# Wide products of a constant on TensorE, twice a piece, in a gated delta-rule scan

**Profile.** One profiled execution on the slowest core, in us unless ns is written; L12 is line 12 of the kernel. 1 busy time (PEld: TensorE's weight loads), 2 busy tenths in 40 slices (PEclk: granted clock), 3 DMA queues, 4 the chain that ended last, 5 costly groups with the idle time before them and its releaser, 6 DMA issues. The chain is left out here.

```text
span 4494.8 us, 220692 instructions
## 1 busy us (share of the span) xinstructions
PE 3667.2 (82%) x96612; PEld 2632.9 (59%) x96612; DVE 2478.8 (55%) x4413; ACT 1930.0 (43%) x4724; POOL 643.9 (14%) x321
## 2 busy tenths in 40 slices
PE   5999399998228899999999989888888888876454
PEld 2444144443227787777777877777776777665222
DVE  3555334343596575575665676876876877000333
ACT  3666255554213434434434434555454544332342
POOL 3666345464200000000000000000000000000000
PEclk9999699999555555555555556999898988766677
DMA  2333323232334344443444544655655654222221
GB/s 73 115 115 116 121 74 117 95 114 95 128 122 159 127 160 141 141 159 136 150 148 141 168 144 140 194 177 174 192 175 161 192 171 134 81 76 58 82 81 41
DMA packets 341577, 582.85 MB, mean 130 GB/s; under 512 B 96612, under 2 KB 182544, under 8 KB 341329
## 3 DMA queue, kind: packets, MB, share of 16 engines
q1 hardware_dynamic: 338261, 574.66, 39.0%
q10 hardware_dynamic: 3068, 5.59, 0.3%
HBM read 278.86 MB, written 267.74 MB: 122 GB/s over the span
## 5 line engine op out<-in xcount | busy, mean ns | idle before, releaser
L1198 PE MATMUL c_psP<-c_scur,c_mb 64*32 64x32 f32 (+1 forms) x24832 | 933.4, 216 | 226.5 <-ACT c_scur L933 158.4
L933 ACT ACTIVATE c_scur<-c_psP 128x64 f32<-128x64 f32 x2047 | 453.9, 222 | 1347.5 <-PE c_psP L1198 1298.0
L1198 PEld LDWEIGHTS c_psP<-c_scur,c_mb 64*32 64x32 f32 (+1 forms) x24832 | 679.9, 120 | 366.9 <-issue 264.4
L1218 PE MATMUL c_psD<-c_lqx,c_rr 32*32 32x32 f32 (+1 forms) x16384 | 511.5, 233 | 190.6 <-DVEq L1103 171.9
L1251 PEld LDWEIGHTS c_psM<-c_ysb,c_ld 32*64 32x64 f32 x16384 | 477.9, 184 | 131.8 <-issue 71.8
L1218 PEld LDWEIGHTS c_psD<-c_lqx,c_rr 32*32 32x32 f32 x16384 | 391.7, 131 | 246.8 <-issue 204.8
L1251 PE MATMUL c_psM<-c_ysb,c_ld 32*64 32x32 f32 (+1 forms) x16384 | 523.3, 265 | 0.3
L1218 PE MATMUL c_psC<-c_lqx,c_r 32*32 32x16 f32 (+1 forms) x16384 | 471.7, 203 | 4.2 <-issue 4.2
L771 DVE TENSOR_TENSOR c_tmp<-c_tl 128x120 f32<-128x120 f32 (+14 forms) x480 | 408.1, 850 | 56.2 <-DVE c_rec L1122 42.1
L913 POOL COPY c_save<-c_save 128x64 f32<-128x64 f32 x34 | 13.5, 398 | 2963.4 <-ACTq L940 2960.6
L1218 PEld LDWEIGHTS c_psC<-c_lqx,c_r 32*32 32x32 f32 x16384 | 423.4, 138 | 5.2 <-issue 4.8
(11 more groups left out here) (284 smaller groups left out, 5784.9 us busy)
## 6 DMA issues: line engine op xcount, KB each, us to landing
lv_scr<-c_lv SPq DMA_DIRECT2D x128, 512.0 KB, 5.8
c_ld<-lv_scr SPq DMA_DIRECT2D x128, 512.0 KB
rec_scr<-c_rec SPq DMA_DIRECT2D x128, 384.0 KB, 4.2
c_rc<-rec_scr SPq DMA_DIRECT2D x128, 384.0 KB, 3.6
c_src<-src_scr SPq DMA_DIRECT2D x64, 656.0 KB, 6.1
c_src<-src_scr SPq DMA_DIRECT2D x64, 528.0 KB, 5.9
c_tt<-c_ttr SPq DMA_DIRECT2D x128, 256.0 KB, 2.7
gq_scr<-c_gq SPq DMA_DIRECT2D x64, 384.0 KB, 7.0
```

The lines of the kernel that those rows point to most:

```text
L933: act.activation(scur[:, (k + 1) % 2], psP[:, 0:2 * HD], ACT.Copy).then_inc(s_done, 1)
L1198: last = nc.tensor.matmul(psP[side.start:side.start + w, y:y + HD], mb[side, k, h // 2, m0:m0 + w], scur[side, k % 2, h // 2 * HD:(h // 2 ...
L1218: last = nc.tensor.matmul(ps[r, o:o + n], rr[k][r, u], lqx[r, u, x:x + n], start=True, stop=True)
```

**Timings so far.**

- time, median of 3: 4499.58 us
- time of the profiled execution, its span: 4496.51 us, 4494.8 us
- mean granted TensorE clock: 0.746
- TensorE busy: 3667.2 us (82%)
- VectorE busy: 2478.8 us (55%)
- ScalarE busy: 1930.0 us (43%)
- `advance` (L1198), matmul instructions: 24832, 933.4 us busy
- copy of the state (L933): 2047, 222 ns each

**Reference program.**

```python
xn = layernorm(x)                                   # (1, 8192, 512)
q, k, v = silu(xn @ Wq), l2norm(silu(xn @ Wk)), silu(xn @ Wv)
log_f, a = log_sigmoid(xn @ Wf1 @ Wf2), -k * sigmoid(xn @ Wg)
def step(S, (qt, kt, vt, at, gft)):
    S1 = S + at[:, None] * (kt @ S)
    S2 = exp(gft)[:, None] * S1
    S3 = S2 + at[:, None] * (kt @ S2) + kt[:, None] * vt
    return S3, qt @ S3
out = [0, 0, o] of each token, flattened, last 8192 rows
attn = layernorm(out * sigmoid(xn @ Wo1 @ Wo2)) * ln_w @ Wout
return x + attn + fp8_gemm(xn, kernel) + bias
```

**Modification.** A constant tile `wide` of ones (128x512, float32) is added. A function `dense` issues n products of the 128x128 identity with it, each 128x512 in float32, into a PSUM bank; their results are overwritten by what is written there next. In turns that run the state but read no outputs (2 to 9), three of them are issued before the products of the rows of each piece, after the wait for the bank and ahead of the wait for the rows; the order of those two waits is swapped in all items. Two more are issued before the second half of the maps, in all turns but those that both make products and read outputs (so in 2 to 9 and in 16 and 17). Nothing is taken out.

```diff
+    wide = sb("wide", [P, 512])
...
-            for t in (lmask, qmask, cmask):
+            for t in (lmask, qmask, cmask, wide):
                 link(pool.memset(t[:], 1.0))
...
+            def dense(bank, n):
+
+                for _ in range(n):
+                    nc.tensor.matmul(bank[:, 0:512], ident[:], wide[:], start=True, stop=True)
+
...
                             pe.wait_ge(m_read, jo * 2 + half + 1 + 1)
                             settle(pe, passed_pe)
+                            if half == 1 and not (make and out_q):
+                                dense(psM, 2)
...
                     def product_part(first, n):
                         if first == 0:
+                            pe.wait_ge(prods_free, j + 1)
+                            settle(pe, passed_pe)
+                            if out and not out_q:
+                                dense(psD, 3)
                             pe.wait_ge(rows_l, j + 1 + 1)
-                            settle(pe, passed_pe)
-                            pe.wait_ge(prods_free, j + 1)
                             settle(pe, passed_pe)
```

**Predicted.** TensorE at the low clock was taken to bound turns 2 to 9; about 1.7 us saved on each of 64 pieces (110 us) plus some 30 us in the last turns gave 4500 - 140 = 4360 us, range 4250 to 4530.

**After the run.** Slower: a run takes 4.2% more time than it did.

The changed kernel takes 4681.4 us, the median of 4 runs (4677.37 to 4691.56), against 4492.51 us for the kernel before beside it: a ratio of 1.0424, 95% interval 1.0384 to 1.0465. The profiled execution has a span of 4675.7 us, 180.9 us more than the 4494.8 us of before, although its mean granted clock rose from 0.746 to 0.85.

What follows compares the result with a forecast made beforehand.

Steps and rivals of the forecast that it cites:

- the prediction's sum: Whole kernel: 4500 - 140 = 4360 us, from about 110 us over 64 pieces and some 30 us in the last turns.
- TensorE bounds these turns, at the low clock: Turns 2 to 9: TensorE busy 102.52 of 112 us at granted clock 0.56, VectorE and ScalarE well below.
- The bursts of full width lift the clock: Turns 2 to 9: full-width bursts, one of 5 us at the low clock, should lift the clock.
- Five products cost 4.3 us a piece, at the high clock: Chain of the state: a product costs about 0.86 us, five 4.3 us at the high clock, 8.5 us at the low.
- The small products hold the clock until the lull between turns: Turns 2 to 9, after the bursts: densely running small products should hold the high clock until the lull between turns.
- A piece without wide products takes 13.5 to 14 us at the high clock: Pieces without outputs: estimated 13.5 to 14 us, under the 18.4 us with outputs; with 4.3 us of products, 18 us.
- The two last turns gain some 30 us: Two last turns, clock 0.67: 1.7 us of products a piece, may gain some 30 us net.
- The strongest way to the other side: Clock high only during bursts: a piece pays 6 us, less 3 us gain; about 4700 us; slower by over 1%: 0.16.

**Why the prediction was wrong.**

The prediction said 4360 us, faster by 3%; the kernel takes 4681 us, slower by 4.2%.

The main cause: the wide products stand almost in full in the chain of the state, and the clock can't give back what they cost. With the same five products on one 32x32 part of the array the clock stayed at 0.50 in all pieces of turns 2 to 9, the mean piece went from 20.0 to 28.4 us and the kernel to 5119 us; on the whole array the clock rises and returns 438 us of this, which leaves the 4681 us measured and a loss of 189 us. Of this loss 133.5 us lie in turns 2 to 9, 25 us in the two last turns, which got two products a piece, and 25 us in turns 10 to 15, which got none (see the last part).

In the terms of the prediction's sum, a piece should have paid 4.3 us and got back about 6 us (from 19.7 to 13.5 or 14 us); it paid 6.9 us and got back 4.6 us. Both terms missed, step by step:

**TensorE bounds these turns, at the low clock.** Right. It was busy 102.52 of 112 us at 0.56, and with the clock kept low nearly all that was added showed in the time (8.4 of 8.6 us a piece).

**The bursts of full width lift the clock.** Right. The granted clock went from 0.56 to 0.85 in a stretch of turns 2 to 9, and the same number of columns on one 32x32 part of the array did not lift it.

**Five products cost 4.3 us a piece, at the high clock.** Wrong: they cost 6.9 us, 4.85 us for the three and 2.0 us for the two, by the distance from a burst's start to the next instruction, averaged over the 64 pieces. At 2.4 GHz they would cost 2.74 + 1.92 = 4.7 us. The three run mostly at 1.2 GHz, because the clock has fallen before them in 63 of 64 pieces: in one piece followed in detail TensorE waits 0.76 us for a copy of the maps, then does the light Y products, and the clock goes to 0.50. This is 2.2 us a piece, 140 us over 64 pieces, as much as the whole gain that was forecast.

**The small products hold the clock until the lull between turns.** Wrong, and this is the step from which the previous one follows. The clock does hold at 0.96 in the turns with outputs, but those have twice the instructions in a step of the state. With only the three products kept, the clock fell in some pieces 3 to 4 us behind the burst, while TensorE was busy 1.96 and then 1.58 of 2 us. With the three moved to before the Y products they took 2.8 us, but in most pieces the clock fell within 4 us and stayed low until the next burst, and the kernel took 4783 us. With bursts in three places of each piece the clock still fell in most pieces: 4670 us with six products, 4792 us with eight.

**A piece without wide products takes 13.5 to 14 us at the high clock.** Wrong: it is 15.0 us, from pieces of kernels with more such products that ran at 1.00 from end to end (22.43 us with eight products, 20.70 us with six), less their bursts. So the clock is worth about 19.7 - 15.0 = 4.7 us a piece, and the five products cost 4.7 us even at 2.4 GHz. Had the clock held all through, the change would have brought next to nothing: against the mean piece of 20.0 us some 0.3 us, 20 us in the whole kernel. That was also seen directly: with the three products moved to before the Y products, five pieces ran at a clock of 0.97 to 0.98 and took 20.1 to 20.3 us, where the kernel before takes 20.5 us in the same turns. As it was, the mean piece went from 20.0 to 22.2 us: 6.9 us paid and 4.6 us back, nearly all that the clock has to give, because most of the low time lay in the burst of three itself. The clock nearly halves the time of a wide product, but not that of a step: a step with the rows' products of two chunks was 0.90 us at the low clock (before the change) and 0.72 us at the high one. The eight instructions on the state took 0.42 us at the low clock and 0.32 us at the high one, and ScalarE's copy of the state took 0.22 us at either. The Trainium skill ("TensorE: Matmul & The Clock Gate", section "Part 1: The HAM clock gate (the "warmup" mystery)") tells of nearly twice the rate for 128x128 products issued back to back, once the clock is up. Here that holds for the wide products themselves, where a burst of three held up the steps for 5.1 us on average at a mean clock of 0.54 (in the run without the two before the maps) and for 2.74 us at 1.00, and not for the chain around them.

**The two last turns gain some 30 us.** Wrong in sign: +25 us. There two products a piece took about 3.5 us (16 pieces, 56 us), mostly at the low clock, and the clock gave back about half. In the run that kept only the three before the rows, and so had none in these turns, the two last turns took 323 us, against 329 us before and 354 us with them.

**The strongest way to the other side** (the clock rises only during the bursts and falls between them; a piece pays 6 us, less 3 us of partial gain; about 4700 us) had the direction right and came near in time, but not by its mechanism. The clock stood high for most of the time between the bursts and low in the burst of three, and a piece lost 2.2 us net and not 3 us; 50 us of the loss came from the other turns. That 4700 is so near 4681 is in part luck. The trace of the kernel before did not settle whether small products hold the clock: the clock fell there behind the transposes, at the start of a turn, but TensorE was also idle most of that time (busy time, granted clock, DMA share, GB/s):

```profile
2070.00:2072.00 2.00, 0.74 (x36) 0.66 0.04 15
```

What stays open: what brings the clock down (the short waits or the small products), and why it fell sooner in some pieces than in others of the same kernel; the trace shows only what was granted.

**What to carry to other kernels.**

Before buying clock with products that do no work, work out the ceiling: the length of the loop at the high clock without them (here 15.0 us against 19.7), and their own price at the high clock (4.7 us); if that leaves nothing, no placement of them helps. Here three other placements or numbers of them, and each of the two bursts alone, were all slower than the kernel without them, by 112 to 304 us. Take the high-clock length from steps of this very work that ran at 1.00, not by scaling busy time, since a loop of small products with another engine's copy in each step can gain far less than half (here 4.7 of 19.7 us). Then look where in the loop the clock falls: a burst just behind that place runs at the low clock and costs more (here 4.85 us against 2.74 us), and a burst moved ahead of it can leave the steps behind without a clock to run at.

**What the runs showed that was not expected.**

The turns with outputs and products, which the change leaves alone but for the order of two waits, took 25 us more (964.8 to 990.0 us), and between 981 and 990 us in every variant profiled. The swapped waits are in every variant too, so that no run tells what they cost alone. In turns 10 to 15 the waits of TensorE that end in nothing shown ("issue"), on the product of the state, grew from 9.0 us to 35.9 us. Waits in the changed kernel, engine, line, what for, us in total, times, longest:

```profile
PE c_psP L1204 <- issue: 35.9, 10, 6.6
```

and TensorE's timeline at the end of one of them, which stands at the first product of a turn:

```profile
3079.47 0.27 PE L1204 MATMUL c_psP<-c_scur,c_mb 64*32 64x32 f32 x2 [6.07 <-issue]
```

The page's row of the instruction queue, before and after:

```profile
q8 instruction: 69, 1.13, 0.1%
```

```profile
q8 instruction: 96, 1.57, 0.1%
```

The kernel's own code loads took 27 packets more. The trace places them: turns 10 to 15 have 49 such packets in the changed kernel and 21 before, and the rest of the kernel has as many as before to within one. Each of the four longest waits of this kind (5.8 to 6.6 us, each at the first product of a turn) has two or three of these packets inside it, as has the one long wait before the change (8.1 us, at the same place of a turn). So it is likely that code loads hold up TensorE there: 27 us more of such waits stand beside the 25 us. No run changed the code alone, and the other variants show 96 to 123 packets, without following the number of products.

A product of 512 columns on one 32x32 part of the array takes about as long as one on the whole of it at the same clock (the three before the rows: 1055 ns an instruction; the run with the three alone on the whole array has 1035 ns, mostly at the low clock), and left the clock at 0.50, where the whole array lifted it.
